# The second attention's score matmuls taken two heads at a time in 32-row groups, and the order tables of the engines rewritten

## The chip, the cores and the metric

The kernel runs on all 8 NeuronCores of one Trainium2 chip. The batch of 16 sequences is divided, two sequences to each core, and the cores exchange nothing. The metric is the device time of the slowest core in microseconds (us), the median of several executions. In what follows PE is TensorE (its weight loads are shown apart as PEld), DVE is VectorE, ACT is ScalarE, POOL is GpSimd and SP is SyncE.

## What is computed

Four residual layers, each on the layer norm of what came before. All tensors are float32; x is [16, 256, 128].

```python
x = x + attn0(layernorm(x))   # 16 query heads, 4 key heads of 64, LoRA, rotary positions
x = x + ffn0(layernorm(x))    # 8 experts of 512, the best 2 weighted, all 8 computed
x = x + attn1(layernorm(x))   # 16 heads of 8
x = x + ffn1(layernorm(x))    # 32 experts of 64 and a shared one, the best 4 weighted

def attn1(x, W_qkv, b_qkv, W_out, b_out):
    q, k, v = split(x @ W_qkv + b_qkv, 3)          # each [B, 256, 16 heads, 8]
    energy = einsum('bqhe,bkhe->bqhk', q, k)
    attn = softmax(energy, axis=-1) / sqrt(128)
    out = einsum('bihv,bvhd->bihd', attn, v)
    return out.reshape(B, N, E) @ W_out + b_out
```

## The kernel before, in words

**Two sequences per core** (s = 0, 1; NS = 2) of 256 tokens each, in T = 2 tiles of 128. The program is written engine by engine. On each engine a table of words (TENSOR_ORDER, SCALAR_ORDER, VECTOR_ORDER, POOL_ORDER, from L80) is walked from its start to its end; a word names a piece of work (`up0` a pair of hidden chunks of the first expert layer, `down0` one token tile of one of its experts, `max1` and `exp1` the two score products of the second attention), and `*2` repeats it. `pieces_of` turns a table into pieces with numbers. An engine never leaves the order of its table: a piece whose semaphore wait is not yet met holds up everything behind it.

**The stages on PE** are the first attention (`roped`, `scores`, `turnp`, `outs`, `project0`), the first expert layer (`up0`, `down0`), the second attention (`qkv1`, `fill1`, `max1`, `again1`, `exp1`, `out1`, `token1`, `attn1`, `project1`) and the second expert layer (`up1`, `spread1`, `down1`). They overlap at their ends: the second attention of sequence 0 begins while the first expert layer of sequence 1 is still running.

**The second attention.** The 16 heads of 8 channels are laid out with 32 rows each (PAD1 = 32): rows 0 to 23 hold high and low parts of q and k, so that one float32r product gives nearly float32 scores; row 24 (ROWS_M) holds minus the row maximum on the query side and 1 on the key side. Four heads (HPG = 4) stand in one group of 128 rows, G1 = 4 groups a sequence. For each head:

- `scores1(u)` (L708) computes the scores with queries on the partitions: two matmuls (one for each token tile) from 32 rows into bank 2 or 3, by turns.
- `maxima1(u)` (L1594) on DVE reduces that bank to minus the maxima, into row 24 of the stack (L1597). `scores1(u)` waits until the maxima of u - 2 are taken, so that one bank is filled while the other is reduced.
- `turn_again` (L724) transposes the four heads of a group, now with their maxima, once more, and `copy_again` (L1039) on ACT writes them out.
- `scoresT(u)` (L732) computes the scores again with keys on the partitions, shifted by the maxima, into bank 0 or 1 by turns, and `exp1(u)` (L1046) on ACT takes the exponential of the whole bank. `scoresT(u)` waits for the exponential of u - 2.
- `outputs1` (L747) multiplies four heads' probabilities by v, each head in its own 32 columns; `copy_group` (L1054) takes the result out.

Most heads of `scoresT` read keys padded to 128 rows: `k_alone` holds for every head of a group a copy in which only that head's 32 rows are not zero, so the matmul uses all 128 rows (and all four heads' queries). With NALONE = (3, 4) this holds for three heads of four in sequence 0 and for all in sequence 1; the fourth of sequence 0 reads its 32 rows. `k_alone` is cleared by a POOL DMA from a tensor of zeros (`clear`) and filled by SP DMAs from the turned keys, which `scoresT` waits for (`alone_ready`). The weights `spread` share the memory of the first of the two copies, so their load waits until they are used up.

After the first sequence's attention, DVE carries `divide1`, `copy_aT1`, `add_attn1` with its layer norm, `split_xT` and the gate as steps of a generator; a word `side0` or `side1` in VECTOR_ORDER does one step of sequence 0 or 1.

Of the kernel before, what the change touches and what calls it, by code (L numbers as in the profile page):

```python
# [25 lines left out]
P = 128  # L26
NB, S, D = 16, 256, 128
NS = NB // NCORES
T = S // P
# [50 lines left out]
    "foldw*2 foldo foldw*2 xT0 foldo roped*5 values scores roped scores roped xT0 scores roped turnp*2 scores "  # L80
    "turnp*2 roped outs roped scores outs roped turnp*2 roped turnp*2 outs values scores*2 turnp*2 outs roped "
    "scores roped outs turnp*2 roped scores roped outs turnp*2 roped scores*2 turnp*2 roped outs turnp*2 roped "
    "outs roped scores outs turnp*2 project0 turnp scores*2 turnp project0 turnp*2 outs scores outs turnp*2 outs "
# [11 lines left out]

SCALAR_ORDER = (
    "highw foldo*2 highw ropek highw high*2 values high highw exps*3 scale*2 exps scale*2 exps*3 pair exps scale "
    "pair scale*3 exps*2 values scale*2 pair exps*4 pair scale*3 pair exps scale exps pair exps*2 scale*4 exps*2 "
    "pair exps pair exps scale*3 exps*2 scale*3 exps*2 scale pair exps scale pair exps scale pair scale exps*2 "
    "pair scale*2 exps pair exps scale pair scale up0*2 pair up0*2 pair langs0 experts0 up0*16 langs0 experts0 "  # L100
# [3 lines left out]

VECTOR_ORDER = (
    "side0*11 sumw side0 side1*3 side0 sumw side1 side0 side1*2 sumw*2 spin*4 side1 sum*3 low spin low side1*2 "
# [15 lines left out]

POOL_ORDER = (
    "loww*3 load0 loww sum high low sum*2 high*2 low sum*2 high low*2 foldo*2 high sum*2 low sum high*2 low*2 "
    "low1*5 sum*2 high low high*2 low*2 sum high low1*3 sum low high sum low1*2 high sum high low*2 sum*2 low1*2 "
    "high*2 sum low*2 low1*5 high low*2")

# [1670 lines left out]
```

## Time and profile before

| | us |
|---|---|
| median of 3 runs | 249.83 |
| lowest and highest | 249.33, 250.28 |
| profiled execution, its own time | 249.06 |
| its span on the slowest core (core 3) | 247.3 |
| spans of the 8 cores | 244.7 to 247.3 |

The profiled execution lies 0.77 us under the median, and 1.8 us of its time lie outside the span. Stage by stage on PE, read from where the first matmul of a kind stands: first attention up to about 98 us, first expert layer up to about 159 us with the second attention's first scores in it, second attention up to about 194 us, second expert layer to the end. PE is busy 94% of the span, DVE 75%, ACT 61%, POOL 24%. A matmul's busy time counts its latency, so that matmuls that follow each other overlap: how long PE really needs for a row of them is read from the distance of their starts.

### The profile page before, as it was taken

The page shows a single profiled execution, that of the slowest core. Times are in us where ns is not written, and L with a number is a line of the kernel's source. Part 1 is how long each engine was busy: PE and PEld are TensorE (multiplying, and loading weights), DVE is VectorE, ACT ScalarE, POOL GpSimd, SP SyncE. Part 2 cuts the span into 40 slices and gives each one's busy share as a digit, 9 for nine tenths or more (in the row PEclk, how much of TensorE's full clock was granted, in tenths as well). Part 3 has the DMA queues.
Part 4 walks back from the last instruction along what each step waited for, and adds up shares of the span by engine and source line. Part 5 has one row for each costly group of instructions (what it writes and reads, how often), then busy time and mean ns, then how long its engine had stood idle before and what let it go on. Part 6 is the DMA issues. An engine that isn't in the chain of part 4 may idle for free.

```text
span 247.3 us, 5601 instructions; the slowest of 8 cores (244.7 to 247.3 us)
## 1 busy us (share of the span) xinstructions
PE 233.3 (94%) x1902; PEld 199.8 (81%) x1902; DVE 185.1 (75%) x624; ACT 150.0 (61%) x394; POOL 58.3 (24%) x104
## 2 busy tenths in 40 slices
PE   6697799999999999999999999998999989999995
PEld 4577687777778678999999988966666788999995
DVE  3457978879878972867469867575698899899672
ACT  2233878898989999453465643676557933733140
POOL 1215859969897020020000000000000000000000
PEclk9999979999999999999999999999999999999999
DMA  5998800022013997050000200440340000000000
GB/s 121 324 269 281 290 4 3 1 85 56 33 36 89 337 298 258 0 183 1 0 3 1 64 3 0 175 167 0 78 150 34 3 0 0 4 0 3 0 21 24
DMA packets 5929, 21.01 MB, mean 85 GB/s; under 512 B 1493, under 2 KB 2854, under 8 KB 5006
## 3 DMA queue, kind: packets, MB, share of 16 engines
q1 hardware_dynamic: 4654, 10.95, 15.4%
q0 software_dynamic: 864, 9.24, 11.0%
q10 hardware_dynamic: 384, 0.46, 0.8%
q8 instruction: 16, 0.26, 0.4%
q14 instruction: 11, 0.09, 0.1%
HBM read 19.47 MB, written 0.26 MB: 80 GB/s over the span
## 4 chain that ended last, share of the span: by engine, by line
PE 78%; DVE 10%; ACT 6%; DMA 2%; issue 2%; ACTq 1%
PE bank L652 11%; PE bank L483 9%; PE bank L478 9%; PE bank L479 7%; PE bank L480 7%; PE bank L856 6%; PE bank L596 6%; PE bank L564 4%; PE bank L744 4%; PE bank L713 3%; PE bank L758 3%; PE bank L608 3%; DMA aT_area<-in_lora_ob 2%; ACT probs L1002 2%; PE bank L839 2%
## 5 line engine op out<-in xcount | busy, mean ns | idle before, releaser
L1032 ACT ACTIVATE h_area<-bank,b 128x256 f32<-128x256 f32 x64 | 25.5, 477 | 25.5 <-PE bank L480 16.1
L1067 ACT ACTIVATE k_area<-bank,b 128x256 f32<-128x256 f32 x34 | 15.9, 475 | 26.2 <-PE bank L480 26.1
L652 PE MATMUL bank<-w,h_area 128*128 128x128 f32 x256 | 30.9, 276 | 0.0
L995 ACT ACTIVATE probs<-bank,nmax 128x256 f32<-128x256 f32 x64 | 29.9, 488 | 1.3 <-DVE nmax L1326 1.1
L652 PEld LDWEIGHTS bank<-w,h_area 128*128 128x128 f32 x256 | 29.7, 192 | 0.3
L1002 ACT ACTIVATE probs<-probs,rsums 128x256 f32<-128x256 f32 x64 | 28.0, 527 | 1.9 <-DVE rsums L1334 1.9
L478 PE MATMUL bank<-xT_l,w_h 128*128 128x256 f32 x88 | 26.0, 295 | 0.6 <-DVE stage L1625 0.6
L480 PE MATMUL bank<-xT_h,w_h 128*128 128x256 f32 x88 | 25.3, 288 | 0.0
L1302 DVE COPY probs<-bank 128x512 f32<-128x512 f32 x32 | 21.2, 685 | 3.5 <-PE bank L483 3.4
L1326 DVE TENSOR_REDUCE nmax<-bank 128x2 f32<-128x512 f32 x32 | 20.6, 681 | 0.7 <-PE bank L564 0.6
L1046 ACT ACTIVATE probs<-bank 128x512 f32<-128x512 f32 x32 | 18.1, 597 | 4.7 <-PE bank L744 4.3
L478 PE MATMUL bank<-xT_l,w_0h 128*128 128x256 f32 x64 | 19.5, 305 | 0.0
L479 PE MATMUL bank<-xT_h,w_l 128*128 128x256 f32 x68 | 19.2, 282 | 0.0
L483 PE MATMUL bank<-ident,probs 128*128 128x128 f32 x128 | 18.8, 287 | 0.2
L478 PEld LDWEIGHTS bank<-xT_l,w_h 128*128 128x128 f32 x88 | 17.3, 196 | 1.2 <-DVE stage L1625 0.8
L480 PE MATMUL bank<-xT_h,w_0h 128*128 128x256 f32 x64 | 18.1, 282 | 0.0
L479 PE MATMUL bank<-xT_h,w_0l 128*128 128x256 f32 x64 | 18.1, 282 | 0.0
L596 PE MATMUL bank<-probs,v_area 128*64 128x256 f32 x128 | 17.3, 391 | 0.6 <-ACT aT_area L1010 0.6
L483 PEld LDWEIGHTS bank<-ident,probs 128*128 128x128 f32 x128 | 14.7, 146 | 3.6 <-ACT probs L1002 1.7
L1280 DVE TENSOR_TENSOR rope_area<-bank,k_area 128x512 f32<-128x512 f32 x20 | 13.7, 686 | 4.8 <-PE bank L480 4.7
L480 PEld LDWEIGHTS bank<-xT_h,w_h 128*128 128x128 f32 x88 | 17.3, 197 | 0.0
L856 PE MATMUL bank<-w,h_area 128*128 128x128 f32 x136 | 16.6, 275 | 0.0
(215 smaller groups left out, 559.8 us busy)
## 6 DMA issues: line engine op xcount, KB each, us to landing
stage<-in_w SPq DMA_DIRECT2D x4, 544.0 KB, 5.5
w_h<-in_w POOLq DMA_DIRECT2D x1, 2176.0 KB, 15.8
stage<-in_w SPq DMA_DIRECT2D x4, 512.0 KB, 5.1
w<-in_w SPq DMA_DIRECT2D x1, 2048.0 KB, 14.5
w_0h<-in_w POOLq DMA_DIRECT2D x1, 2048.0 KB, 9.8
w_0l<-in_zeros POOLq DMA_DIRECT2D x1, 2048.0 KB, 9.0
wqkv<-in_zeros POOLq DMA_DIRECT2D x1, 1536.0 KB, 12.8
w<-in_w SPq DMA_DIRECT2D x1, 1088.0 KB, 11.3
```

Source lines behind the costliest of these rows:

```text
L478: pe.matmul(dst, lh, rl, start=True, stop=False)
L479: pe.matmul(dst, ll, rh, start=False, stop=False)
L480: return pe.matmul(dst, lh, rh, start=False, stop=True)
L483: return pe.transpose(dst, block_in, ident[:, :])
L596: mm = pe.matmul(bank[6][HD * b:HD * (b + 1), 0:S], v0[:, s, k, 2 * c + b, :], probT[:, (2 * p + b) % 4, k, :], start=(k == 0), stop=(k == 1),
L652: mm = pe.matmul(bank[4 + ee % 2][:, t * D:(t + 1) * D], hT[:, (ee % 2) * 4 + c, t * P:(t + 1) * P], w2_0[:, 4 * (ee % E0) + c, :], start= ...
L856: mm = pe.matmul(bank[(3, 7)[s]][:, t * D:(t + 1) * D], h1T[:, x % 4, j, t * P:(t + 1) * P], w2_1[:, c, :], start=(n == 0 and t == 0), sto ...
L995: act.activation(prob[:, i % 4, t, :], s_bank(i)[:, t * S:(t + 1) * S], ACT.Exp, bias=nmax[:, i % 4, t:t + 1], accum_out=psums[:, i % 4, t ...
L1002: act.activation(prob[:, i % 4, t, :], prob[:, i % 4, t, :], ACT.Copy, scale=rsums[:, i % 4, t:t + 1]).then_inc(prob_ready, 1)
L1032: act.activation(hT[:, c % 8, :], bank[n % 2][:, c % 2 * S:(c % 2 + 1) * S], ACT.Gelu, bias=b1_0[:, c % C0:c % C0 + 1]).then_inc(hid0_read ...
L1302: dve.tensor_copy(probT[:, i % 4, :, :].rearrange("p k s -> p (k s)"), bank[4 + i % 2][:, :])\
L1326: dve.tensor_reduce(nmax[:, i % 4, :], s_bank(i)[:, :].rearrange("p (t s) -> p t s", t=T), AX_X, ALU.max, negate=True).then_inc(max_ready, 1)
```

## The change

Three things.

First, `scores1` and `scoresT` are called once for two heads. For each token tile they issue a matmul of head 2n into the first bank and one of head 2n + 1 into the second, from two different groups of 32 rows. Both banks belong to one piece: a piece of `scores1` waits for both maxima of the piece before, a piece of `scoresT` for both exponentials. DVE and ACT still take one head per instruction and may begin with the first bank when its last matmul is done.

Second, the padded keys are gone: `scoresT` reads 32 rows for every head. The clears, the 14 copies on SP, their semaphores and the tensor of zeros go, and the load of `spread` moves to where the first clear stood.

Third, all four tables are new.

```diff
-                def scores1(u):
-                    s, h, g, j = h1_of(u)
-                    rows = slice(PAD1 * j, PAD1 * (j + 1))
-                    pe.wait_ge(turned1_out, 4 * s + (2 if g < 2 else 4))
-                    if u == 1:
-
-                        pe.wait_ge(turned1_out, 4)
-                    if u >= 2:
-                        pe.wait_ge(max1_ready, u - 1)
-                    for t in range(T):
-                        mm = pe.matmul(bank[2 + u % 2][:, t * S:(t + 1) * S], turn1[s][0][rows, g, t * P:(t + 1) * P],
-                                       turn1[s][1][rows, g, :], start=True, stop=True)
-                    mm.then_inc(scores1_psum, 1)
+                def scores1(n):
+
+                    s, h, g, j = h1_of(2 * n)
+                    pe.wait_ge(turned1_out, 4 * s + (2 if n and g < 2 else 4))
+                    if n:
+                        pe.wait_ge(max1_ready, 2 * n)
+                    for t in range(T):
+                        for b in range(2):
+                            rows = slice(PAD1 * (j + b), PAD1 * (j + b + 1))
+                            mm = pe.matmul(bank[2 + b][:, t * S:(t + 1) * S], turn1[s][0][rows, g, t * P:(t + 1) * P],
+                                           turn1[s][1][rows, g, :], start=True, stop=True)
+                            if t == T - 1:
+                                mm.then_inc(scores1_psum, 1)
...
-                def scoresT(u):
-                    s, h, g, j = h1_of(u)
-                    rows, k = slice(PAD1 * j, PAD1 * (j + 1)), turn1[s][1]
-                    if j < NALONE[s]:
-                        rows, k = slice(0, P), k_alone[s][:, j]
-                        pe.wait_ge(alone_ready[s][g // 2], 16 * NALONE[s])
-                    pe.wait_ge(again_ready, u // HPG + 1)
-                    if u < 2:
-                        pe.wait_ge(hid0_ready, 2 * C0)
-                    else:
-                        pe.wait_ge(exp1_ready, u - 1)
-                    for t in range(T):
-                        mm = pe.matmul(bank[u % 2][:, t * S:(t + 1) * S], k[rows, g, t * P:(t + 1) * P],
-                                       turn1[s][0][rows, g, :], start=True, stop=True)
-                    mm.then_inc(scoresT_psum, 1)
+                def scoresT(n):
+
+                    s, h, g, j = h1_of(2 * n)
+                    pe.wait_ge(again_ready, 2 * n // HPG + 1)
+                    pe.wait_ge(*((exp1_ready, 2 * n) if n else (hid0_ready, 2 * C0)))
+                    for t in range(T):
+                        for b in range(2):
+                            rows = slice(PAD1 * (j + b), PAD1 * (j + b + 1))
+                            mm = pe.matmul(bank[b][:, t * S:(t + 1) * S], turn1[s][1][rows, g, t * P:(t + 1) * P],
+                                           turn1[s][0][rows, g, :], start=True, stop=True)
+                            if t == T - 1:
+                                mm.then_inc(scoresT_psum, 1)
...
-                clear(0)
+                pool.dma_start(spread, a["spread"]).then_inc(spread_loaded, 16)
```

Of the tables two lines of TENSOR_ORDER stand for all:

```diff
-    "bias0 max1*2 down0*2 max1*2 up0*2 max1*2 up0*2 max1*2 up0 down0*4 max1*2 exp1*2 down0*2 again1 exp1*2 again1 "
...
+    "down0*2 exp1 max1 down0*2 exp1 again1 max1 exp1 again1 exp1 again1 turn3 out1 exp1 qkv1*2 exp1 out1 exp1 "
```

What they do on the engines is shown at three places. On PE in the first attention, about its middle (L596 and L582 are `outs` with 64 columns, L564 and L550 `scores` with 64 rows, L483 and L469 transposes, the rest `roped`). Before:

```order
L596 MATMUL bank<-probs,v_area 64x256 x4
L483 MATMUL bank<-ident,probs 128x128 x8
L478 MATMUL bank<-xT_l,wqkv 128x256
L479 MATMUL bank<-xT_h,wqkv 128x256
L480 MATMUL bank<-xT_h,wqkv 128x256
L478 MATMUL bank<-xT_l,w_h 128x256
L479 MATMUL bank<-xT_h,w_h 128x256
L480 MATMUL bank<-xT_h,w_h 128x256
L564 MATMUL bank<-kT_area,w_l 128x256 x24
```

And now, the same stretch:

```order
L582 MATMUL bank<-probs,v_area 64x256 x4
L550 MATMUL bank<-kT_area,w_l 128x256 x24
L464 MATMUL bank<-xT_l,wqkv 128x256
L465 MATMUL bank<-xT_h,wqkv 128x256
L466 MATMUL bank<-xT_h,wqkv 128x256
L464 MATMUL bank<-xT_l,w_h 128x256
L465 MATMUL bank<-xT_h,w_h 128x256
L466 MATMUL bank<-xT_h,w_h 128x256
L469 MATMUL bank<-ident,probs 128x128 x8
```

The two kinds that use part of the array now stand side by side instead of apart. Counted over the whole of TENSOR_ORDER ahead of the first `up0`, the shape in which the array is used changes 51 times before and 44 times now; over the whole table 114 and 107 times.

On PE where the scores of sequence 1 begin (L713 and L698 are `scores1`, L744 and L726 `scoresT`, L758 and L741 `outputs1`, L483 and L469 transposes: of the stacks by rope_area, of the outputs by aT_area, of attn1n by wo). Before:

```order
L758 MATMUL bank<-probs,aT_area 32x256 x8
L713 MATMUL bank<-w_0h 128x256 x4
L744 MATMUL bank<-kT_area 128x256 x2
L483 MATMUL bank<-ident,rope_area 128x128 x8
L713 MATMUL bank<-w_0h 128x256 x2
L758 MATMUL bank<-probs,aT_area 32x256 x8
L713 MATMUL bank<-w_0h 128x256 x4
L483 MATMUL bank<-ident,aT_area 128x128 x8
L483 MATMUL bank<-ident,rope_area 128x128 x2
L713 MATMUL bank<-w_0h 128x256 x4
L744 MATMUL bank<-w_0h,w_0l 128x256 x4
L483 MATMUL bank<-ident,wo 128x128 x2
```

And now:

```order
L726 MATMUL bank<-kT_area 128x256 x4
L698 MATMUL bank<-w_0h 128x256 x4
L469 MATMUL bank<-ident,rope_area 128x128 x8
L741 MATMUL bank<-probs,aT_area 32x256 x8
L698 MATMUL bank<-w_0h 128x256 x4
L469 MATMUL bank<-ident,aT_area 128x128 x8
L698 MATMUL bank<-w_0h 128x256 x4
L469 MATMUL bank<-ident,rope_area 128x128 x2
L469 MATMUL bank<-ident,wo 128x128 x2
L726 MATMUL bank<-w_0h 128x256 x4
L698 MATMUL bank<-w_0h 128x256 x4
L767 MATMUL bank<-wo 128x128 x2
```

In the row before, single heads of L713 stand between other work and use the free one of two banks; now each piece fills both banks, and one kind of piece (L726) stands right ahead of the other (L698).

On DVE in the same part of the program (L1597 and L1565 are the maxima, L1495 and L1463 with the line behind them `divide1`, L1505 and L1473 `copy_aT1`, L1510 and L1478 with the statistics `add_attn1`). Before:

```order
L1597 TENSOR_REDUCE rope_area<-bank 128x2 x5
L1495 RECIPROCAL rsum<-bank 128x16 x2
L1498 TENSOR_TENSOR wo<-bank,rsum 128x128 x2
L1597 TENSOR_REDUCE rope_area<-bank 128x2 x2
L1505 COPY wo<-bank 128x256
L1597 TENSOR_REDUCE rope_area<-bank 128x2 x2
L1510 TENSOR_TENSOR xres<-bank,xres 128x256
L1233 BN_STATS stats<-xres 128x6 x2
```

And now:

```order
L1565 TENSOR_REDUCE rope_area<-bank 128x2 x4
L1463 RECIPROCAL rsum<-bank 128x16 x2
L1466 TENSOR_TENSOR wo<-bank,rsum 128x128 x2
L1565 TENSOR_REDUCE rope_area<-bank 128x2 x2
L1473 COPY wo<-bank 128x256
L1565 TENSOR_REDUCE rope_area<-bank 128x2 x2
L1478 TENSOR_TENSOR xres<-bank,xres 128x256
L1201 BN_STATS stats<-xres 128x6 x2
```

The side steps move ahead by one maximum, to the joint between two pieces.

## Rows read from the trace of the kernel before

**Rows 1.** Spans of the cores and their mean granted TensorE clock.

```profile
core 3: 247.3 us, clock 0.993
```

**Rows 2.** The page: the chain of work that ended last, by engine.

```profile
PE 78%; DVE 10%; ACT 6%; DMA 2%; issue 2%; ACTq 1%
```

**Rows 3.** Busy time by stretch: us, then PE, PEld, DVE, ACT, POOL, clock, DMA.

```profile
30.00:98.00 68.00, 67.15 (x581) 52.85 (x582) 54.48 (x132) 63.02 (x207) 44.49 (x75) 0.97 0.35 109
98.00:138.00 40.00, 39.74 (x339) 39.06 (x338) 28.46 (x131) 21.23 (x48) 1.49 (x4) 1.00 0.10 30
138.00:158.80 20.80, 20.80 (x173) 18.72 (x171) 13.97 (x34) 9.14 (x22) 0.53 (x1) 1.00 0.12 35
158.80:173.70 14.90, 13.96 (x118) 10.09 (x116) 9.66 (x36) 11.36 (x23) 0.00 (x0) 1.00 0.32 120
173.70:193.70 20.00, 19.58 (x170) 13.55 (x167) 17.10 (x51) 12.96 (x28) 0.53 (x1) 1.00 0.28 81
```

**Rows 4.** Timeline of PE: start us, us, engine, line, out<-in, shape, count.

```profile
149.17 0.51 PE L713 MATMUL bank<-kT_area 32*128 32x256 f32 x4
149.60 0.38 PE L478 MATMUL bank<-xT_l,w_0h 128*128 128x256 f32 x1
149.82 0.28 PE L479 MATMUL bank<-xT_h,w_0l 128*128 128x256 f32 x1
149.94 0.28 PE L480 MATMUL bank<-xT_h,w_0h 128*128 128x256 f32 x1
...
151.02 0.28 PE L480 MATMUL bank<-xT_h,w_0h 128*128 128x256 f32 x1
151.23 0.71 PE L713 MATMUL bank<-kT_area 32*128 32x256 f32 x4
151.86 0.38 PE L478 MATMUL bank<-xT_l,w_0h 128*128 128x256 f32 x1
```

**Rows 5.** Timeline of PE where the first padded heads stand.

```profile
158.83 0.74 PE L744 MATMUL bank<-kT_area,wqkv 128*128 128x256 f32 x4
159.41 0.27 PE L652 MATMUL bank<-w,h_area 128*128 128x128 f32 x1
```

**Rows 6.** Timeline of PE about the third piece of the second sequence.

```profile
176.61 0.50 PE L713 MATMUL bank<-w_0h 32*128 32x256 f32 x4
```

**Rows 7.** Timeline of DVE through the maxima of sequence 1.

```profile
174.25 1.29 DVE L1597 TENSOR_REDUCE rope_area<-bank 128x2 fp32r<-128x512 f32 x2 [3.17 <-PE bank L713]
175.72 0.69 DVE L1597 TENSOR_REDUCE rope_area<-bank 128x2 fp32r<-128x512 f32 x1 [0.17 <-PE bank L713]
177.15 1.29 DVE L1597 TENSOR_REDUCE rope_area<-bank 128x2 fp32r<-128x512 f32 x2 [0.74 <-PE bank L713]
178.38 0.37 DVE L1495 RECIPROCAL rsum<-bank 128x16 f32<-128x16 f32 x2
...
189.33 0.68 DVE L1597 TENSOR_REDUCE rope_area<-bank 128x2 fp32r<-128x512 f32 x1
190.08 0.42 DVE L1262 COPY xT<-bank 128x256 f32<-128x256 f32 x1
```

**Rows 8.** The chain of work in order of time: how soon PE follows DVE.

```profile
166.74 0.43 DVE xT_l L1267
...
167.22 0.45 PE bank L478
```

**Rows 9.** Timeline of ACT: table and first exponentials, later the copies of two fills.

```profile
158.36 1.28 ACT L1046 ACT_TABLE_LOAD   x1
159.66 1.08 ACT L1046 ACTIVATE probs<-bank 128x512 f32<-128x512 f32 x2
...
172.39 1.09 ACT L1022 ACTIVATE w_0h<-bank 128x512 fp32r<-128x512 f32 x2 [0.33 <-PE bank L483]
```

**Rows 10.** The chain of work in order of time: two fills, one group's output.

```profile
171.91 0.87 PE bank L483 x8
172.79 1.00 PE bank L758 x16
```

More of the change, by code:

```diff
@@ L79 @@
 TENSOR_ORDER = (
[L80 to L83, printed above, removed]
[11 rows of a table removed]
-SCALAR_ORDER = (
[L97 to L100, printed above, removed]
[3 rows of a table removed]
@@ L105 @@
-VECTOR_ORDER = (
-    "side0*11 sumw side0 side1*3 side0 sumw side1 side0 side1*2 sumw*2 spin*4 side1 sum*3 low spin low side1*2 "
-    "low side1 max*2 spin side1 max side1 spin inv*2 side1*2 inv max*2 probT inv probT spin max inv max spin max "
-    "probT*2 inv*2 spin inv max spin probT*2 max spin inv*2 probT*2 max*2 probT max*2 inv*2 spin inv probT spin "
-    "max probT*2 spin inv*2 max*3 inv spin probT*2 spin inv*2 max*4 probT*2 spin probT spin probT spin inv*3 "
[12 rows of a table removed]
+    "foldw*3 foldo xT0 foldw foldo roped*4 values roped scores*2 roped*2 xT0 scores roped turnp*2 roped scores "
@@ new lines @@
+    "outs turnp*2 roped scores outs roped turnp*2 roped turnp*2 outs scores*2 values turnp*2 roped outs scores "
+    "roped turnp*2 roped outs scores roped turnp*2 roped outs scores*2 roped turnp*2 roped outs turnp roped "
+    "scores outs turnp*2 project0 turnp*2 outs scores*2 turnp project0 turnp*2 outs scores outs turnp*2 outs "
+    "scores turnp*2 outs turn2 turnp outs turnp up0*2 turnp outs turnp logits0 up0*2 outs down0 project0*2 up0 "
[10 rows of a table added]
+SCALAR_ORDER = (
+    "highw*3 foldo*2 ropek high*2 values high highw exps*3 scale*2 exps*2 scale*2 exps pair exps*2 scale*4 pair "
+    "exps*2 scale*2 exps values pair exps*2 pair scale*2 exps*2 scale pair scale exps*3 pair scale*4 exps*2 "
+    "scale*2 pair exps pair scale exps*2 scale exps pair scale*2 exps*2 scale exps scale pair exps scale pair "
[4 rows of a table added]
@@ new lines @@
+VECTOR_ORDER = (
+    "side0*8 side1*4 side0*2 side1*2 side0 side1 side0 sumw*2 side1 sumw side0*2 side1 sumw spin*3 sum*2 spin sum "
+    "low*2 side1*2 low spin max*2 spin max side1 spin inv*2 side1*2 max*2 spin probT*2 inv*2 max spin max*2 "
+    "probT*2 spin inv*2 max inv*2 spin probT*2 max probT inv spin inv max probT max*2 probT*2 inv spin inv max*2 "
+    "spin probT inv*2 spin probT max*2 spin max probT inv probT spin inv max inv*2 max spin probT*2 spin inv*2 "
+    "probT max*2 spin inv probT max inv probT max probT inv*2 probT max*3 inv probT max side0*3 inv side0*2 inv "
[11 rows of a table added]
@@ L123 @@
 POOL_ORDER = (
-    "loww*3 load0 loww sum high low sum*2 high*2 low sum*2 high low*2 foldo*2 high sum*2 low sum high*2 low*2 "
-    "low1*5 sum*2 high low high*2 low*2 sum high low1*3 sum low high sum low1*2 high sum high low*2 sum*2 low1*2 "
-    "high*2 sum low*2 low1*5 high low*2")
+    "loww*3 load0 loww sum high low sum*2 high*2 low*2 sum*2 high*2 low*2 sum*2 high*2 low sum low foldo*2 low1*4 "
+    "sum low1 high*2 low*2 sum*2 low1 high sum high*2 low*3 low1 sum low1*2 high low1*2 sum high low1 low*2 sum*3 "
@@ L129, in pieces_of @@
+    "low1*2 high*3 low*2 low1*3 low")
 def pieces_of(order):
@@ L248, in transformer_layers @@
                   for n in range(2)] for area in (kT_area[:, :], w1_0h[:, :])]
-        NALONE = (HPG - 1, HPG)
-        k_alone = [area[:, 0:NALONE[s] * G1 * S].rearrange("p (j g s) -> p j g s", j=NALONE[s], g=G1)
-                   for s, area in enumerate((wqkv0, w1_0l))]
         v1 = [aT_area[:, n * T * NH1 * PAD1:(n + 1) * T * NH1 * PAD1].rearrange("p (t h c) -> p t h c", t=T, h=NH1)
@@ L312, in transformer_layers @@
             "qkv1_psum", "qkv1_ready", "stacked1", "turned1", "turned1_out"))
-        alone_zeroed = [signal(f"alone_zeroed{s}") for s in range(NS)]
-        alone_ready = [[signal(f"alone_ready{s}{n}") for n in range(G1 // 2)] for s in range(NS)]
         scores1_psum, max1_ready, again_psum, again_ready, scoresT_psum, exp1_ready, group_psum, o1_ready = map(
@@ L460, in _ @@
                         sp.dma_start(w2_1[:, :, :], a["w2_1"]).then_inc(w2_1_loaded, 16)
-                for s in range(NS):
-                    sp.wait_ge(alone_zeroed[s], 16)
-                    for n in range(G1 // 2):
-                        sp.wait_ge(turned1_out, 4 * s + 2 * n + 1)
-                        for j in range(NALONE[s]):
-                            rows, g = slice(PAD1 * j, PAD1 * (j + 1)), slice(2 * n, 2 * n + 2)
-                            sp.dma_start(k_alone[s][rows, j, g, :].bitcast(F32), turn1[s][1][rows, g, :].bitcast(F32))\
-                                .then_inc(alone_ready[s][n], 16)
                 for s in range(NS):
@@ L1213, in _ @@
                     pool.memset(v1[s][:, :, :, HD1 + 1:], 0.0).then_inc(zeroed, 1)
-                pool.wait_ge(hid0_psum, NS * C0 // 2)
-                clear(1)
-                pool.wait_ge(scoresT_psum, NH1)
-                for n in range(G1 // 2):
-                    pool.wait_ge(alone_ready[1][n], 16 * NALONE[1])
-                pool.dma_start(spread, a["spread"]).then_inc(spread_loaded, 16)
             @block.vector
@@ L1777, in laid_out @@
         "spread": spread.reshape(P, -1),
-        "zeros": np.zeros(C0 * P, f),
     }
```

4 lines of the change are left out of this document (removed), and 49 rows, old and new, of tables (SCALAR_ORDER, TENSOR_ORDER, VECTOR_ORDER).

## The prediction

> **What bounds the kernel now.** I began with the cores: the slowest is core 3 with 247.3 us and a clock of 0.993, so the clock is no matter here [rows 1]. The chain that ended last is PE for 78% [rows 2]. The stretches then say where PE is really full [rows 3]: from 30 to 158.8 us it is idle for 1.1 us of 128.8. From 158.8 on, where exponentials and maxima run against each other, PE is idle for 0.94 and 0.42 us, and in 173.7 to 193.7 DVE is busy for 17.10 of 20.00 us. So PE bounds the first 159 us, and the two halves of the second attention behind that are bound by PE with DVE close under it. The timelines give the prices.
>
> **Price of a change of array shape.** A row of full-array matmuls starts one every 0.12 us (149.82, 149.94). From the last of them to the first with 32 rows it is 0.21 (151.02 to 151.23), and the first full one behind is followed after 0.22 (149.60 to 149.82) [rows 4]. Against 0.12 and 0.12, a change costs 0.09 + 0.10, about 0.2 us. Two heads in two row groups, both ready, take 0.43 us from their first start to the next piece (149.17 to 149.60); when the second is let go later, 0.63 (151.23 to 151.86) [rows 4]. Two padded heads take 0.58 with the entry into the full shape (158.83 to 159.41), so some 0.48 where the shape is already full [rows 5].
>
> **1. First attention: 7 changes of shape fewer** (51 to 44; over the whole table 114 to 107). 7 x 0.2 = 1.4 us. In 30 to 98 PE is idle for 0.85 us, so nothing but the shape changes is there to be saved, and ACT is busy for 63.0 of 68.0 us [rows 3], so there is room for it. Bounds: 0, if an engine has to wait in the new order for what stood further ahead, and -1.4. I take -1.2, near the full end, since ACT keeps about 4 us of slack.
>
> **2. 98 us to the first exponential: two pieces of scores leave.** Before, 16 heads of sequence 0 stand there in 8 places of about 0.5 us (between the 0.43 and 0.63 above), each with 0.19 around it; now 12 heads stand in 6 places of 0.43. 8 x 0.69 - 6 x 0.62 = 1.8 us off PE. But a piece now waits for both maxima: from its start to the first maximum 0.54 us (176.61 to 177.15) [rows 6, 7], two maxima 1.29 [rows 7], and 0.05 until PE follows (167.17 to 167.22) [rows 8]: 1.9 us a round. Between the third and fourth piece the table has only two `down0` (8 matmuls, 1 us) beside the 0.43, so PE waits there for about 0.4. Sum -1.4, between -1.8 and -1.0.
>
> **3. First exponential to the first scores of sequence 1: 14.9 us now.** Here PE sheds most: 28 of the 32 heads of `scoresT` no longer have full-array matmuls of their own. But ACT now goes in rounds: start of the piece to first exponential 0.54 as above, two exponentials 1.08 [rows 9], 0.05 back: 1.7 us, with nothing in the second bank meanwhile. The table wants six such rounds before the seventh piece can start, 10.2 us; two copies of turned groups (`again1`) stand ahead of the seventh and eighth head, the second of them behind maxima taken in the same stretch, 0.7; the transpose of the third norm and the first output (1.00 [rows 10]) stand ahead of the fifth piece, 1.0; the table load, 0.1 late as now [rows 9], 0.1; then the seventh piece with its way out, 0.6, the third output 1.0, two fills 0.87 [rows 10], their copies 1.09 [rows 9], 0.4 of latencies. That is 16.0, against 14.9: +1.1. Bounds: -0.4, if the chain of `side1` (norm, qkv, bias, stack) is all that counts, as it takes 12.5 us now from the last `down0`, which stands 2 us into the stretch; and +1.8.
>
> **4. The scores of sequence 1 to the first `up1`: 20.0 us now.** DVE goes almost without a gap from 177.15 to 190.01; ahead of that it waits 0.17 + 0.74 [rows 7]. Now it is 8 rounds of at least 1.9 us, 15.2, in which the 0.6 of each round that DVE isn't reducing must be filled by the side steps (some 5 us: division, norm, copies). In six rounds they are there. In the first they aren't: they need the outputs of all four groups. PE has two fills (0.87) and an output (1.00) to do ahead of the second piece, so DVE waits some 1.2 us instead of 0.17, and the division comes whole behind the second piece. A little is lost where DVE comes back to a bank just filled, 0.1 in each of 5 rounds; and one step (the output bias, moved ahead of the gate's start) delays the gate's exponential, behind which two heads wait: 0.4. Against that the 0.74 goes. -0.7 + 1.0 + 0.5 + 0.4 = +1.2. Bounds: -1.0, if all the holes are filled and the last group comes sooner, and +2.4.
>
> **5. The rest.** Same pieces, 53.6 us, nothing moved past the end; 0. The padded keys' loads and copies ran beside full engines, and their removal saves no time: at most a landing that held the first padded head of sequence 1, 0.3 us, in the bounds of 4. `spread` is loaded earlier on POOL, which has nothing else queued behind it but memsets that are needed much later.
>
> **Sum:** -1.2 - 1.4 + 1.1 + 1.2 + 0 = -0.3 us against the profiled execution of 249.06, which lies 0.77 below the median of 249.83. On the scale of the median 249.5. The measurement can tell about 0.5%, 1.25 us, so this is no change.
>
> What PE sheds by the shape alone is small, 0.43 us for four matmuls instead of 0.48 [rows 4, 5], and two maxima take 1.29 [rows 7]. The Trainium skill (TensorEngine Tiling, section PSUM Bottleneck) warns of this: tiling makes TensorE faster but not the emptying of PSUM, and after it the copies may become the bound. By PE's rows alone the sum would be that of rival A below, 246.6; by this rule it goes from the forecast towards rival B.
>
> **The rivals.** *A. The bound stays PE, and what it sheds comes through.* For it speaks that PE is on 78% of the chain, and that the many holes of DVE are only 0.6 us each, about what a side step takes. Then 3 and 4 give 0 and 1 and 2 come whole: -1.4 - 1.8 = -3.2, 246.6. If PE's savings behind 159 us came through too (now 28 padded heads of 0.24 and 14 places of about 0.48, then 10 places of one piece at 0.43, 8 of two pieces side by side at 0.67, and 4 more entries of 0.19: 13.4 - 10.5 = 2.9 us), 243.7. *B. One bank pair less: slower.* A piece of `max1` and one of `exp1` stand one behind the other on PE; PE can't pass a piece that waits, so each round takes the longer of both chains and PE's own 0.67. Its place is steps 3 and 4, 15 rounds; its price is what DVE and ACT stand still in each. It decides from 0.1 us a round over what 3 and 4 count, since 15 x 0.1 lifts the sum from -0.3 to +1.2. With step 1 at 0, step 2 at -1.4 and 3 and 4 at their ends it is -1.4 + 1.8 + 2.4 = +2.8, 252.6; the middle of this case is +1.9, 251.7. Against it: the tables put outputs and transposes into most of the gaps. *C. The two heads don't run beside each other*, 0.63 instead of 0.43 a piece [rows 4]: 32 x 0.2 = 6.4 us on PE, of which the idle PE of 3 and 4 hides two thirds: +2, 251.5. The 0.50 us of one row of four matmuls with a latency of 0.28 in it [rows 6] speaks against this.
>
> **How the numbers follow.** Chances: forecast 0.40, A 0.33, B 0.23, C 0.04. The forecast reaches from 248.0 to 251.0, of which I give 0.32 within 0.5% of the median before (248.6 to 251.1), 0.06 below, 0.02 above; A is below but for 0.03; B and C are above but for 0.03. Faster 0.36, within 0.5% 0.38, slower 0.26. The range for 8 in 10 takes A to below its plain value and B nearly to its end: 245.8 to 252.3; the forecast's own is 248.0 to 251.0.
>
> **What would show it.** Step 1: the last output of the first attention (L596) comes 1.2 us earlier. Step 2: the first exponential, at 159.66 now, starts 2.6 us earlier. Step 3: from there to the first maximum of sequence 1 (174.25) it is about 15.7 us instead of 14.6. Step 4: DVE shows a wait of over 1 us behind the first two maxima of sequence 1, and PE shows idle time of 3 to 5 us in the second attention where it shows 1.4 now; with A it would stay under 2. C shows in the distance of starts within a piece. I am wrong if the new tables leave a wait in the first attention, where I looked at shapes alone, or if the side steps don't fit the holes.

## The result: 2% slower, and TensorE at half its clock in the second attention

| | us |
|---|---|
| before, median of 4 runs beside it | 249.68 |
| after, median of 4 runs | 254.91 (254.13 to 255.30) |
| ratio after to before | 1.0203, 95% interval 1.0169 to 1.0237 |
| after, profiled execution: its own time, span of the slowest core | 255.30, 253.5 |

The forecast was 249.5 with a range of 245.8 to 252.3; the time lies above the range. In all that follows a ratio leaves out executions in which one die ran slower at a lower clock, while a median in us takes in all of them, so that the two can differ by up to a per cent, and of e1's profile, which is such an execution, only the undisturbed cores 4 to 7 are read. The first view already shows what is different. The cores of the changed kernel, where [rows 1] had 0.993:

```profile
core 0: 250.3 us, clock 0.945
core 1: 253.4 us, clock 0.919
core 6: 251.4 us, clock 0.917
core 7: 253.5 us, clock 0.938
```

All eight lie between 0.917 and 0.946, and before between 0.972 and 1.000. The page's row of the granted clock, 40 slices of the span, says where. Before:

```profile
PEclk9999979999999999999999999999999999999999
```

After:

```profile
PE   5799799999999999999999999699889999999995
PEclk9999679999999999999999999959955599999999
```

Slice 27 and slices 30 to 32 of this row of clocks (164.8 to 171.1 and 183.8 to 202.8 us) stand at 5: half, 1.2 instead of 2.4 GHz. PE's row shows 8 or 9 tenths in those slices, so it isn't a pause. By stretch, in the columns of [rows 3] (us, PE, PEld, DVE, ACT, POOL, clock, DMA), core 7 after:

```profile
30.00:98.00 68.00, 67.38 (x582) 53.46 (x579) 55.79 (x143) 62.49 (x202) 41.83 (x70) 0.97 0.33 108
98.00:138.00 40.00, 39.83 (x340) 39.29 (x339) 27.48 (x125) 22.72 (x53) 1.49 (x4) 1.00 0.10 29
138.00:158.80 20.80, 20.80 (x180) 18.83 (x178) 13.90 (x30) 9.35 (x21) 0.00 (x0) 1.00 0.01 2
...
155.83:174.93 19.10, 16.25 (x127) 10.43 (x126) 10.80 (x38) 10.35 (x22) 0.00 (x0) 0.82 0.00 0
174.93:199.62 24.69, 21.97 (x165) 12.95 (x165) 18.35 (x61) 12.72 (x28) 0.00 (x0) 0.70 0.01 2
```

The last two are the stretches of steps 3 and 4: first exponential to the first scores of sequence 1, and from there to the first `up1`. Against [rows 3] the first three read alike; the last two are 19.10 for 14.9 and 24.69 for 20.0, with the clock at 0.82 and 0.70.

What half the clock does to PE's prices stands in PE's timeline of the changed kernel (start, us, engine, line, out<-in, shape, count):

```profile
149.58 0.50 PE L698 MATMUL bank<-kT_area 32*128 32x256 f32 x4
150.01 2.05 PE L638 MATMUL bank<-w,h_area 128*128 128x128 f32 x16
...
164.44 1.94 PE L741 MATMUL bank<-probs,aT_area 128*32 128x256 f32 x16
166.31 0.79 PE L726 MATMUL bank<-kT_area 32*128 32x256 f32 x4
167.03 0.69 PE L464 MATMUL bank<-wqkv_l,xT_h 128*128 128x384 f32 x1
...
176.38 1.07 PE L741 MATMUL bank<-probs,aT_area 128*32 128x256 f32 x16
177.38 0.50 PE L698 MATMUL bank<-w_0h 32*128 32x256 f32 x4
```

From start to start, one group's output takes 1.00 us at full clock (176.38 to 177.38) and 1.87 at half (164.44 to 166.31); a piece of two heads takes 0.43 (149.58 to 150.01) and 0.72 (166.31 to 167.03).

On DVE the maxima of sequence 1 (compare [rows 7]):

```profile
175.47 1.29 DVE L1565 TENSOR_REDUCE rope_area<-bank 128x2 fp32r<-128x512 f32 x2 [3.61 <-PE bank L698]
177.92 1.29 DVE L1565 TENSOR_REDUCE rope_area<-bank 128x2 fp32r<-128x512 f32 x2 [1.17 <-PE bank L698]
179.16 0.37 DVE L1463 RECIPROCAL rsum<-bank 128x16 f32<-128x16 f32 x2
179.56 0.49 DVE L1466 TENSOR_TENSOR wo<-bank,rsum 128x128 f32<-128x128 f32 x2
179.97 1.28 DVE L1565 TENSOR_REDUCE rope_area<-bank 128x2 fp32r<-128x512 f32 x2
...
181.90 1.29 DVE L1565 TENSOR_REDUCE rope_area<-bank 128x2 fp32r<-128x512 f32 x2 [0.32 <-PE bank L698]
...
183.96 0.67 DVE L1565 TENSOR_REDUCE rope_area<-bank 128x2 fp32r<-128x512 f32 x1
...
186.31 0.69 DVE L1565 TENSOR_REDUCE rope_area<-bank 128x2 fp32r<-128x512 f32 x1 [0.40 <-PE bank L698]
...
189.01 0.69 DVE L1565 TENSOR_REDUCE rope_area<-bank 128x2 fp32r<-128x512 f32 x1 [0.50 <-PE bank L698]
```

Rounds of two maxima start 2.05, 1.93 and 2.06 us apart while the clock is full (177.92 to 183.96), and 2.35 and 2.70 apart once it is at half (183.96 to 189.01).

**The stages over all cores.** In the table each figure is the median over the eight cores of a distance between starts on PE; the smallest and largest stand in brackets. "Outputs" is the last output of the first attention, "exponential" the first `scoresT`, "scores 1" the first `scores1` of sequence 1.

| us | start to first `roped` | to outputs | to exponential | to scores 1 | to first `up1` | to the last matmul |
|---|---|---|---|---|---|---|
| before | 16.2 | 79.4 | 62.2 | 14.9 | 20.1 | 50.5 |
| after | 14.3 | 78.8 | 60.5 | 19.9 (19.1–21.3) | 24.4 (23.9–24.7) | 51.0 |

The first `scoresT` starts at 157.8 before and 153.8 after, so 4.0 us are won by then. The two stages of the second attention, taken as one distance, lose 9.1 (34.9 to 44.0), the rest 0.5. That is +5.6, the measured +5.2 but for what medians don't add up.

### The profile page after: what moved, and what is told of

Same layout as the page of the kernel before. It is cut to its first block, busy times and chain, and to the rows that moved or that the text cites. A ratio compares the mean times of both kernels' runs of the same rounds, so it can differ in the third digit from the quotient of the medians.

```text
span 253.5 us, 5550 instructions; the slowest of 8 cores (250.3 to 253.5 us)
## 1 busy us (share of the span) xinstructions
PE 237.6 (94%) x1902; PEld 201.0 (79%) x1902; DVE 186.3 (73%) x624; ACT 150.8 (59%) x394; POOL 57.3 (23%) x102
## 4 chain that ended last, share of the span: by engine, by line
PE 77%; DVE 13%; issue 3%; DMA 3%; ACT 2%; ACTq 1%; DVEq 0%
PE bank L638 11%; PE bank L464 10%; PE bank L469 9%; PE bank L465 8%; PE bank L466 8%; PE bank L839 6%; PE bank L550 5%; PE bank L582 5%; PE bank L741 5%; DMA aT_area<-in_lora_ob 3%; PE bank L726 2%; PE bank L698 2%; PE bank L594 2%; PE bank L822 2%; DVE newton L1216 1%
## 5 line engine op out<-in xcount | busy, mean ns | idle before, releaser
L638 PE MATMUL bank<-w,h_area 128*128 128x128 f32 x256 | 32.7, 278 | 0.0
L638 PEld LDWEIGHTS bank<-w,h_area 128*128 128x128 f32 x256 | 30.4, 192 | 1.1 <-issue 0.4
L1050 ACT ACTIVATE k_area<-bank,b 128x256 f32<-128x256 f32 x34 | 16.2, 476 | 24.3 <-PE bank L466 24.2
L464 PE MATMUL bank<-xT_l,w_h 128*128 128x256 f32 x88 | 27.2, 309 | 0.0
L1029 ACT ACTIVATE probs<-bank 128x512 f32<-128x512 f32 x32 | 17.5, 598 | 11.4 <-PE bank L726 11.4
L1294 DVE TENSOR_REDUCE nmax<-bank 128x2 f32<-128x512 f32 x32 | 21.3, 683 | 1.9 <-PE bank L550 1.6
L469 PE MATMUL bank<-ident,probs 128*128 128x128 f32 x128 | 18.7, 286 | 0.3 <-DVE probs L1270 0.3
L464 PEld LDWEIGHTS bank<-xT_l,w_h 128*128 128x128 f32 x88 | 18.0, 204 | 1.0 <-issue 0.6
L1557 DVE SCALAR_TENSOR_TENSOR xres<-bank,cw,xres 128x128 f32<-128x128 f32 x32 | 9.7, 346 | 11.5 <-PE bank L638 11.1
L466 PEld LDWEIGHTS bank<-xT_h,w_h 128*128 128x128 f32 x88 | 17.9, 204 | 0.0
L469 PEld LDWEIGHTS bank<-ident,probs 128*128 128x128 f32 x128 | 14.8, 146 | 3.4 <-issue 2.8
L839 PE MATMUL bank<-w,h_area 128*128 128x128 f32 x136 | 17.5, 276 | 0.0
```

What stands on the lines that cost most here:

```text
L464: pe.matmul(dst, lh, rl, start=True, stop=False)
L466: return pe.matmul(dst, lh, rh, start=False, stop=True)
L469: return pe.transpose(dst, block_in, ident[:, :])
L638: mm = pe.matmul(bank[4 + ee % 2][:, t * D:(t + 1) * D], hT[:, (ee % 2) * 4 + c, t * P:(t + 1) * P], w2_0[:, 4 * (ee % E0) + c, :], start= ...
L839: mm = pe.matmul(bank[(3, 7)[s]][:, t * D:(t + 1) * D], h1T[:, x % 4, j, t * P:(t + 1) * P], w2_1[:, c, :], start=(n == 0 and t == 0), sto ...
L1029: act.activation(probT1[:, u % NP1, :, :].rearrange("p k s -> p (k s)"), bank[u % 2][:, :], ACT.Exp).then_inc(exp1_ready, 1)
```

## The experiments

Two questions. Does the clock fall because of what the matmuls are (32 rows instead of 128), or because PE waits in the new order? And is the lost time the clock's, or the order's and the banks'? Theory **rows**: matmuls that fill only 32 rows of the array don't hold the granted clock up where full-height ones do; the padding did. The rivals are **order** and **idle**. By **order** the tables and the two-bank pieces make the time, and the clock only goes along; by **idle** the clock falls because PE waits, whatever the height of its matmuls.

### Padding and order apart

*e1: the kernel before without the padded keys, its order kept.*

```diff
-                    if j < NALONE[s]:
-                        rows, k = slice(0, P), k_alone[s][:, j]
-                        pe.wait_ge(alone_ready[s][g // 2], 16 * NALONE[s])
```

> The kernel before with one edit: the padded keys are gone, every head of scoresT reads its 32 rows; one head a piece, two banks by turns, the old tables. Theory 'idle' (the clock falls since PE stands still while pieces that fill both banks wait for DVE and ACT): double buffering is kept, so PE hardly waits; clock stays at 0.97 or more on all cores, time within 1% of 249.7, about +1 to +2 us for the changes of shape that 28 heads now bring. Theory 'rows' (matmuls with 32 rows alone let the clock fall, and the padding kept it up): the clock falls to half in 160 to 200 us as in the changed kernel, mean 0.92 to 0.95, time 253 to 256.

*e2: the kernel before with the new tables, each two-head word written as two heads, so one head a piece, and the padding kept.*

```diff
-    "bias0 max1*2 down0*2 max1*2 up0*2 max1*2 up0*2 max1*2 up0 down0*4 max1*2 exp1*2 down0*2 again1 exp1*2 again1 "
+    "up0*2 max1*2 down0*2 exp1*2 max1*2 down0*2 exp1*2 again1 max1*2 exp1*2 again1 exp1*2 again1 turn3 out1 "
```

> The kernel before with the new tables alone: padded keys, one head a piece (where the new table has one piece the two heads stand one behind the other), so banks still alternate. Theory 'idle': PE may begin the first head of a pair as soon as the older bank is free, some idle time goes; clock falls less than in the changed kernel or not, time 247 to 250, since the first part of the program (up to the first exponential) was 4 us shorter in the changed kernel. Theory 'rows': clock stays full because of the padding, 246 to 249. Theory 'order' (the new tables by themselves make the second attention slow): 253 or more.

*e3: both, no padding and the new tables with one head a piece.*

> New tables and no padded keys, but one head a piece with banks by turns: against the changed kernel (254.9) only the pairing of banks is undone. Theory 'idle': the clock falls less, time 249 to 252. Theory 'rows': the clock falls as in the changed kernel, 253 to 256. If single buffering by itself were the price and the clock an aside, it gains the waits only, about 2 us: 252 to 253.

*e4: the changed kernel with the old tables; a piece of two heads stands where the second head stood.*

```diff
-    "down0*2 exp1 max1 down0*2 exp1 again1 max1 exp1 again1 exp1 again1 turn3 out1 exp1 qkv1*2 exp1 out1 exp1 "
+    "again1 down0 bias0 max1 down0*2 max1 up0*2 max1 up0*2 max1 up0 down0*4 max1 exp1 down0*2 again1 exp1 "
```

> The changed kernel's code (pieces of two heads in both banks, no padding) in the old tables, each piece at the place of its second head. Theory 'idle' and 'rows' alike: clock falls, 254 to 259, since the gain of the new tables in the first part is missing (+4) and the pieces wait for each other. If the new order of the second attention was what made it slow, this one is at 250 to 252.

*e11: the changed kernel, its tables and its two-bank pieces, with the padded keys back. Its score matmuls of `scoresT` fill 128 rows again and run head by head.*

```diff
+                    pe.wait_ge(alone_ready[s][g // 2], 16 * NALONE[s])
+                    for b in range(2):
+                        rows, k = slice(PAD1 * (j + b), PAD1 * (j + b + 1)), turn1[s][1]
+                        if j + b < NALONE[s]:
+                            rows, k = slice(0, P), k_alone[s][:, j + b]
```

> The changed kernel, its tables and its pieces of two heads in two banks, with the padded keys back: each score matmul fills 128 rows again, so the two heads of a piece run one after the other. Theory rows: the clock falls less than in the changed kernel and not on every core (0.97 or more on most), first exponential to first up1 37 to 42 us, time 249 to 252. Rival idle (the clock falls because TensorE waits for the two-bank pieces, not because of their height): it falls as in the changed kernel, 253 to 257 us.

| | order, pieces | padding | us | ratio to before (95%) | exponential to `up1`, us |
|---|---|---|---|---|---|
| before | old, one head | yes | 249.87 | 1 | 34.9 |
| e1 | old, one head | no | 253.0 | 1.0127 (1.0073–1.0181) | 35.6 |
| e2 | new, one head | yes | 249.95 | 1.0003 (0.9976–1.0029) | 40.2 |
| e3 | new, one head | no | 256.14 | 1.0249 (1.0197–1.0300) | 43.8 |
| e11 | new, two heads | yes | 250.06 | 1.0017 (0.9992–1.0043) | 39.4 |
| after | new, two heads | no | 254.91 | 1.0203 (1.0169–1.0237) | 44.0 |
| e4 | old, two heads | no | 262.39 | 1.0502 (1.0448–1.0556) | 46.8 |

Each ratio is to the kernel before as it ran beside that kernel (249.29 to 249.87 us). The last column is the median over the cores, of e1 over cores 4 to 7 (35.6 to 37.4).

Each pair that differs in the padding alone says the same: without it 1.3% slower in the old order, 2.5% in the new one with one head a piece, and with two heads 2.0% instead of 0.2%. So the whole loss comes with the padded keys' going, the one part of the change that step 5 had priced at nothing. The clock goes with it in every pair. Between the first exponential and the first `up1` the cores stood at half clock for 0 us before and 3 to 8 in e1, for 0 to 14 in e2 and 21 to 29 in e3, for 3 to 7 in e11 and 22 to 29 in the changed kernel.

Not every expectation held. The time of e1 is at the lower end of what **rows** said, that of e11 within it. e3 ends 0.1 us above its range, and e4 3 us above the 254 to 259 that both theories gave it. e2, with the clock falling in spite of the padding, fits what was written for **idle** (247 to 250) and lies 1 us above the range for **rows**, so by itself it doesn't speak for **rows**. e4 also shows what the pairing costs in the old tables: against e1, 253.0 us, it is 9.4 us longer, and PE stands idle in it for 6.4 to 7.6 us from scores 1 to `up1`, where it did for 0.4 before. In the new tables the pairing costs nothing: the changed kernel, at 254.91, is no longer than e3 at 256.14.

e11's windows, core 5, over the same two stages:

```profile
153.68:171.67 17.99, 16.56 (x129) 11.11 (x127) 10.88 (x39) 10.47 (x23) 0.00 (x0) 0.91 0.30 117
171.67:192.82 21.15, 18.74 (x165) 12.56 (x166) 17.79 (x57) 12.74 (x29) 0.53 (x1) 1.00 0.26 77
```

PE waits here for 1.43 and 2.41 us, and the clock keeps up but for 3.4 us: 17.99 and 21.15 for the changed kernel's 19.10 and 24.69. e1 is the other half of the argument. Two cores of its profile, scores 1 to `up1`, the same instructions in the same order, first core 4:

```profile
173.02:193.57 20.55, 20.03 (x171) 13.02 (x167) 16.89 (x51) 13.04 (x28) 0.00 (x0) 0.91 0.01 2
```

and core 6:

```profile
172.26:194.58 22.32, 21.84 (x171) 14.28 (x167) 17.83 (x58) 13.11 (x28) 0.00 (x0) 0.81 0.01 2
```

PE is idle for 0.52 and 0.48 us, as little as before (0.42), and the clock falls all the same; core 6, longer at half, takes 1.8 us more. So **idle** is not what this fall needs. Yet the order matters to the clock too: e2 keeps the padding, and on seven of its cores the clock fell for 3 to 14 us. On the eighth it never did, and so core 7 of e2 shows the new order at full clock:

```profile
153.70:170.48 16.78, 15.40 (x129) 10.86 (x127) 10.86 (x39) 10.53 (x23) 0.00 (x0) 1.00 0.34 126
170.48:191.34 20.86, 19.45 (x164) 13.25 (x165) 17.54 (x56) 12.92 (x29) 0.53 (x1) 1.00 0.25 77
```

16.78 and 20.86 against 14.89 and 20.07 before: the new order by itself costs 2.7 us here. It stays even with before only since it reaches the first exponential 5.0 us earlier (152.9 for 157.8, medians of the cores).

### The clock alone: matmuls that nobody reads

*e5: the changed kernel with 72 more matmuls, 4 at each of 18 places of the second attention, into a free bank. e6: the same, with 32 rows instead of 128. Their results are read by nobody.*

```diff
+                    for _ in range(4):
+                        pe.matmul(bank[b][:, 0:S], w13_h[0:128, 0:P], w13_h[0:128, P:P + S], start=True,
+                                  stop=True)
```

```diff
-                        pe.matmul(bank[b][:, 0:S], w13_h[0:128, 0:P], w13_h[0:128, P:P + S], start=True,
+                        pe.matmul(bank[b][:, 0:S], w13_h[0:32, 0:P], w13_h[0:32, P:P + S], start=True,
```

> The changed kernel with 72 more matmuls on PE whose results nobody reads: four of 128 rows and 256 columns at 18 points of the second attention, ahead of a piece that waits for ACT, DVE or the norm. Nothing else is touched. Theory 'clock' (the time behind 158 us was lost because PE did too little there and was given half its clock): the clock stays at its upper level through 160 to 200 us, the stretch from the first exponential to the first up1 shrinks from 44.3 us to 37 to 40 though PE has 8.6 us more to do, time 248 to 251. Theory 'rounds' (waits for both banks alone, the clock an aside): 72 x 0.12 us and two changes of shape at most places lengthen it, 257 to 263.

> The same 72 matmuls at the same 18 points with 32 rows instead of 128. If it is only PE standing still that lets the clock fall, this keeps it up as well as 128 rows do, 247 to 251. If matmuls with 32 rows do not keep the clock up, it falls as in the changed kernel and the additional work comes on top: 255 to 262.

Measured: e5 249.78 us, ratio 1.0027 (1.0004 to 1.0051); e6 263.15 us, 1.0554 (1.0526 to 1.0581). e5 comes out as the theory of the clock said, with a distance from the first exponential to `up1` of 40.5 us instead of 37 to 40; e6 is 1 us above the 262 of its range. The two kernels have the same number of matmuls of the same columns at the same places and differ in how many rows they fill. The stages of e5, core 7:

```profile
155.54:172.54 17.00, 16.54 (x156) 12.45 (x156) 10.77 (x38) 10.29 (x22) 0.00 (x0) 1.00 0.00 1
172.54:196.04 23.50, 22.59 (x213) 16.12 (x209) 17.74 (x57) 12.65 (x28) 0.00 (x0) 1.00 0.01 2
```

and of e6, core 3:

```profile
153.71:173.18 19.47, 18.66 (x157) 12.79 (x156) 10.76 (x38) 10.26 (x22) 0.00 (x0) 0.82 0.00 1
173.18:201.90 28.72, 28.25 (x208) 19.47 (x208) 18.73 (x65) 12.75 (x28) 0.00 (x0) 0.63 0.01 2
```

PE is busy for 96% and 98% of the second stage. In e5 the clock stays at 1.00 through both stages on all cores and the second takes 23.50 us; in e6's it is 0.63 and 28.72. A kernel that does 72 matmuls more is 4 to 5 us faster than the one without them (1.0027 against 1.0203), and in these stages it runs at 2.4 GHz. Between e5 and e6 tables, pieces and places are the same and PE is idle for 1.4 and 1.3 us of the two stages, so this settles **rows** against **order** and **idle** for the pair.

The Trainium skill (TensorE: Matmul & The Clock Gate, Part 1: The HAM clock gate) says that this clock has two states, 1.2 and 2.4 GHz, and is set by how busy PE has recently been. Both levels show here, 1.00 against 1.87 us for an output. But that PE shows as busy isn't enough in this case: e6 was busy for 98% of a stage at a clock of 0.63.

*e9 and e10: how few will do. 2 and 1 at each place instead of 4.*

```diff
-                    for _ in range(4):
+                    for _ in range(2):
```

> The changed kernel with half the extra matmuls of the earlier run: 2 instead of 4 at each of the 18 points of the second attention (36 matmuls of 128 rows by 256 columns, their results read by nobody). Theory rows (matmuls that fill only 32 rows don't hold TensorE's granted clock up, a share of full-height ones does): if half the share is still enough, the clock stays full, first exponential to first up1 takes 38 to 39.5 us (40.5 with all 72 of them, 36 x 0.11 us less work) and the time is 247 to 249. If it isn't, the clock falls for one or two stretches and the time is 251 to 254. Rival order (the time after is longer for its order and its banks alone, the clock only goes along): no more than 2 us between this run and the changed kernel whatever the clock does.

> The changed kernel with a quarter of the extra matmuls: 1 at each of the 18 points (18 of 128 rows by 256 columns, read by nobody). Theory rows: the clock falls again on most cores, for less long than without any, first exponential to first up1 39 to 43 us, time 250 to 254. Should the clock stay full: 36.5 to 38.5 us and a time of 245.5 to 248, which would beat the kernel before. Rival order: as the changed kernel, 253 to 255, with a full clock as well.

Measured: e9 257.72 us, ratio 1.0405 (1.0338 to 1.0473); e10 260.18, 1.0395 (1.0353 to 1.0437). Both expectations missed on the slow side. e10 is worse than no extra matmuls at all; e9's four executions, 255.73 to 260.85 us, all lie above the changed kernel's median of 254.91, the fastest by 0.8 us. The granted clock on e9's page, slowest core:

```profile
PEclk9659799999999999999999999779985599999999
```

and on e10's:

```profile
PEclk9999799999999999999999999559755589999999
```

The clock fell in both. In the profiled executions it was at half for 3 to 24 us of the second attention on a core in e9 and for 17 to 38 in e10, where the changed kernel had 24 to 31. So 36 of them keep part of the clock and 18 none of it, and each is paid for, at half clock with about twice its time, and with a change of shape on either side. That their ratios end 2% above the changed kernel's is more than this accounts for in e9, whose profiled execution was its fastest and whose median alone gives 1.034; that stays open. e10, 5.3 us above the changed kernel, also speaks against **order**, which allowed 2 us; e9, at 2.8, does so barely.

### A version that beats both

*e7: padding kept, one head a piece; the new tables up to the first exponential, the old ones behind it. e8: the same without the padding.*

```diff
-    "bias0 max1*2 down0*2 max1*2 up0*2 max1*2 up0*2 max1*2 up0 down0*4 max1*2 exp1*2 down0*2 again1 exp1*2 again1 "
+    "up0*2 max1*2 down0*2 max1*4 exp1*2 down0*2 again1 exp1*2 again1 exp1*2 again1 exp1 out1 exp1 turn3 exp1*2 "
```

> The kernel before, padded keys and one head a piece, with the new tables up to the first exponential and the old ones from there. The new tables reached the first exponential 5.5 us sooner in e2, of which 1.2 us are maxima that they move behind it and that stand ahead of it again here; the old ones kept the clock up behind it. Both parts together: 249.8 - 5.5 + 1.2 = 245.5, between 244.5 and 247; clock full in 155 to 195 us. If the clock falls at this place whatever the order, 249 to 251.

> The same tables as e7 without the padded keys. Theory 'rows': the clock falls behind 180 us as in e1, 3 us over e7, 248.5 to 250. If the padding is needless once the order keeps PE at work: within 1 us of e7.

Measured: e7 248.13 us, ratio 0.9954 (0.9927 to 0.9981), e8 260.21, 1.0354 (1.0273 to 1.0435). e7 takes 34.96 us from the first exponential to `up1`, before 34.94, and reaches the first exponential 1.8 us earlier (156.0 for 157.8). It had been expected at 245.5 and at most 247, from a gain of 5.5 us in e2 that was 5.0, and with a full clock, which fell for 3 us on three cores (between 154 and 161 us). Without padding the same order loses 4%, the largest price of the four pairs; 3 us more had been expected, 248.5 to 250. On e8's cores the clock was at half for 3 to 37 us between the first exponential and `up1`.

*e12: e7 with two of the last down projections two pieces later among the maxima.*

```diff
-    "up0*2 max1*2 down0*2 max1*4 exp1*2 down0*2 again1 exp1*2 again1 exp1*2 again1 exp1 out1 exp1 turn3 exp1*2 "
+    "up0*2 max1*4 down0*2 max1*2 exp1*2 down0*2 again1 exp1*2 again1 exp1*2 again1 exp1 out1 exp1 turn3 exp1*2 "
```

> The kernel that beat both (padded keys, one head a piece, the new order up to the first exponential, the old behind it), with two of the first MLP's last down projections put back between the last pieces of maxima, so that fewer 32-row pieces stand in a row before the first exponential. Theory rows: the short falls of the clock at 153 to 157 us on three cores are gone, time 247 to 248.2. Rival order (those two projections don't matter for the clock): as the earlier run, 248.1, with the short falls still there, or 0.2 to 0.6 us more for the changes of shape that come back.

Measured: 251.54 us, ratio 1.0087 (1.0060 to 1.0114); neither expectation. PE's timeline of e12, core 1:

```profile
152.09 1.20 PE L713 MATMUL bank<-kT_area 32*128 32x256 f32 x4 [0.87 <-DVE k_area L1597]
158.11 1.07 PE L713 MATMUL bank<-kT_area 32*128 32x256 f32 x4 [1.39 <-DVE k_area L1597]
```

and DVE's:

```profile
156.75 0.61 DVE L1589 SCALAR_TENSOR_TENSOR xres<-bank,cw,xres 128x128 f32<-128x128 f32 x2 [3.70 <-PE bank L652]
157.28 2.62 DVE L1597 TENSOR_REDUCE k_area<-bank 128x2 fp32r<-128x512 f32 x4
```

DVE's table was left as it was, so its maxima now stood behind a down projection that PE did later: PE waited 0.87 and 1.39 us, and the clock fell on every core about those waits. The run doesn't test what it was made for; it shows what a wait of that size goes along with.

## Why the prediction was wrong, step by step

**The step that failed is the first sentence of its argument**: "the clock is no matter here". It held for the trace of before. All terms behind it are prices at 2.4 GHz, and the change took away what held that clock up: in the two stages of steps 3 and 4 the granted clock fell to 0.82 and 0.70, and they took 9.1 us more instead of 2.3. With the padded keys put back, and nothing else changed but the order of the four matmuls in a piece (e11), the whole is at 250.06 us instead of 254.91. None of the rivals had it either: B, "slower", had its place right (steps 3 and 4) and its mechanism wrong for most of the sum.

**Start-up, not priced.** The first `roped` starts at 14.3 instead of 16.2 us: -1.9. e2 has it (13.9), e1 doesn't (16.0), so it belongs to the new tables. I had looked at the first attention for shapes alone. What in them does it no run isolates.

**Step 1, -1.2.** The stage took 0.7 less by the medians, 1.1 less by the fastest cores (79.1 to 78.0). The fall of the clock at 8 us, on some cores of either kernel, disturbs the medians. Size about right.

**Step 2, -1.4.** Measured -1.8 (62.24 to 60.45), what PE sheds with no wait taken off: the lower bound. With the other two the first exponential comes 4.0 us earlier, not 2.6.

**Step 3, 16.0 us.** e2's core at full clock took 16.8; e11 took 18.0 on a core with 3.4 us at half clock, of which at most 1.7 is the clock's. That bounds e11 at full clock between 16.3 and 18.0, and e5, which has the changed kernel's own pieces at full clock and 28 of the extra matmuls in this stage, took 17.0. So about +1.9 at full clock, where +1.1 was taken and +1.8 was the bound. The size was a little short; that the rounds of ACT make it is argued and not isolated by a run, since e2, with one head a piece, is as long. In the changed kernel it was 19.9.

**Step 4, 21.2 us.** e11 took 21.1 with two-bank pieces and full clock. The wait that the step named is there, 1.17 us behind the first two maxima of sequence 1 for 1.2, and rounds of 1.93 to 2.06 for "at least 1.9". This step was right in size and in the wait that it named, as long as the clock is full; e2, with one head a piece, took 20.9, so most of the +1.1 belongs to the new order as such. The changed kernel took 24.4. PE's idle time in the second attention is 5.6 us (2.85 + 2.72), predicted 3 to 5, in e11 3.8.

**Step 5, 0 for the rest and the padded keys.** This is where the 2% lie. I priced the padding's removal by what its copies and its matmuls occupy, and both were nearly free. The four pairs above price it at 1.3 to 4.0%.

**Rivals A and C.** A needed PE's savings to come through; with the clock full the second attention still cost 2.7 us more, with 2.8 us of idle PE where A wanted under 2 (e2). C is out: two heads start the next piece 0.43 us after their own start (149.58 to 150.01), as long as two heads one behind the other took before (0.43, [rows 4]). And the citation of the Trainium skill (TensorEngine Tiling, section PSUM Bottleneck), that the emptying may become the bound, agrees with the rows as far as it goes, DVE in rounds with PE waiting between. It doesn't account for the +2.7, which e2 shows with one head a piece and the padding kept, nor for the loss with the clock.

**The sum again.** -1.9 - 0.7 - 1.8 and, at full clock, +1.9 + 1.0 give -1.5, an estimate of 248.2 on the scale of 249.68. That this is near the 249.5 of the forecast is in part luck, as the start-up that was not priced and a step 3 taken too small have opposite signs. No run has the changed kernel at full clock without extra work; e11, 250.06 with a little of the clock lost, is the nearest. The other 6.7 us, up to 254.91, are nearly all in the two stages, as what they took over the same work at full clock (19.9 + 24.4 - 16.8 - 21.1 = 6.4, an estimate, as the 16.8 is e2's).

## What to carry to other kernels

Before small matmuls are packed into row groups, read the granted clock of the stretch and ask what keeps it up: work on PE that looks wasteful, here keys padded with zeros, may be what pays for the full clock of everything around it. A price from a trace holds at that trace's clock, so an edit that changes the height of many matmuls needs its sum a second time with PE's durations at half clock (here 1.00 becomes 1.87 and 0.43 becomes 0.72). And to tell a clock's cost from an order's, add matmuls that nobody reads, once full-height and once not.

## What the runs showed of the hardware that was not expected

- **How many rows the extra matmuls filled decided over the granted clock, and rows of zeros helped too.** 72 matmuls more of 128 rows: clock 1.00 through the second attention on all cores, 249.8 us. The same with 32 rows: 0.63 in its second stage, 263.2 us. In the padded keys 96 of the 128 rows are zero on one side, and they helped as well (four pairs, 1.3 to 4.0%).
- **The fall doesn't need an idle PE.** PE was idle in e1 for 0.5 us of 20.6 and 22.3, and its clock was 0.91 and 0.81.
- **Some may be worse than none.** With 18 extra matmuls the kernel was 4% slower than before, with 36 3 to 4%, with none 2%, with 72 0.3%. Why is open.
- **The fall differs from core to core within one execution** of the same program (e2: none on core 7, 14 us on cores 2 and 5), so a profile of one core can miss it; the view of all cores doesn't.
